# Graph layer with two edge sums: half of the first sum's edges scattered with add to DRAM, the other sums by sorted tiles

**Profiler page.** One profiled execution on the slowest core, in us unless ns is written; L12 is line 12 of the kernel. 1 busy time (PEld: TensorE's weight loads), 2 busy tenths in 40 slices (PEclk: granted clock), 3 DMA queues, 4 the chain that ended last, 5 costly groups with the idle time before them and its releaser, 6 DMA issues.

```text
span 3168.1 us, 63445 instructions
## 1 busy us (share of the span) xinstructions
PE 2506.4 (79%) x12081; PEld 1826.5 (58%) x12081; DVE 2657.1 (84%) x5673; ACT 2005.1 (63%) x5317; POOL 1880.3 (59%) x1875
## 2 busy tenths in 40 slices
PE   1687399889978997898796799889988999877653
PEld 1454266556655665666585566556656666655443
DVE  6888899999998999999874599999999996655556
ACT  1243488668867875887414688668866887766234
POOL 0113677777777777677303477777777777777100
PEclk6788699999999999999997899999999999999887
DMA  4000233343343334333345433353354336334312
GB/s 132 1 0 0 68 98 99 88 99 97 99 91 97 98 96 95 93 99 93 74 138 163 131 104 103 92 104 98 99 82 108 99 99 103 105 105 99 59 33 91
DMA packets 129267, 287.77 MB, mean 91 GB/s; under 512 B 31200, under 2 KB 59798, under 8 KB 129174
## 3 DMA queue, kind: packets, MB, share of 16 engines
q0 software_dynamic: 84480, 230.80, 29.3%
q1 hardware_dynamic: 42918, 53.84, 5.3%
q10 hardware_dynamic: 1776, 2.23, 0.2%
HBM read 260.68 MB, written 26.06 MB: 91 GB/s over the span
## 4 chain that ended last, share of the span: by engine, by line
issue 29%; DVE 25%; PE 20%; DVEq 19%; DMA 3%; ACT 2%; POOL 2%; ACTq 0%; POOLq 0%; SPq 0%
PE bank L1081 19%; DVEq L876 13%; DVE agg L884 10%; DVE ohr L830 5%; DVE mov L639 5%; DMA ring<-g_table,idx_all 2%; DVEq L884 2%; DVEq L883 1%; DVEq L829 1%; DVE cum L755 1%; ACT dist L536 1%; POOL dist L414 1%; POOL oh L411 1%; POOL ring L424 1%; DMA ring<-x_scratch 1%
## 5 line engine op out<-in xcount | busy, mean ns | idle before, releaser
L1081 PE MATMUL bank<-oh,ring 128*128 128x256 f32 x7040 | 1856.0, 396 | 242.0 <-DVE agg L884 123.0
L1081 PEld LDWEIGHTS bank<-oh,ring 128*128 128x128 f32 x7040 | 1239.4, 193 | 517.2 <-issue 251.5
L884 DVE TENSOR_TENSOR agg<-bank,agg 128x512 f32 x1760 | 1202.9, 683 | 188.4 <-PE bank L1081 123.2
L424 POOL DMA_INDIRECT ring<-in_edge_attr,idx_all x880 | 899.2, 1022 | 327.7 <-issue 187.2
L424 POOL DMA_INDIRECT ring<-g_table,idx_all x880 | 862.7, 980 | 298.1 <-issue 183.7
L549 ACT ACTIVATE oh<-dist 128x256 f32<-128x256 f32 x1760 | 645.8, 407 | 277.5 <-PE bank L1081 230.7
L830 DVE SCALAR_TENSOR_TENSOR ohr<-iota,cst 125x256 f16<-125x256 f16 x1600 | 744.6, 477 | 83.9 <-PE bank L1081 67.9
L536 ACT ACTIVATE dist<-iota,nlst 128x256 f32<-128x256 f32 x1760 | 746.7, 494 | 15.0 <-ACT nlst L530 2.4
L1081 PE MATMUL bank<-mov,ohr 125*128 125x220 f16 x1920 | 343.9, 262 | 132.5 <-DVE mov L639 125.5
L542 ACT ACTIVATE smov<-iota,scst 125x220 f16<-125x220 f16 x560 | 236.7, 469 | 204.9 <-PE bank L1081 201.8
L1081 PEld LDWEIGHTS bank<-mov,ohr 125*128 125x128 f16 x1920 | 141.8, 98 | 342.1 <-DVE mov L639 291.9
(11 more groups left out here) (178 smaller groups left out, 1655.0 us busy)
## 6 DMA issues: line engine op xcount, KB each, us to landing
ring<-in_edge_attr,idx_all POOLq DMA_INDIRECT x880
ring<-g_table,idx_all POOLq DMA_INDIRECT x880
x_scratch<-ring SPq DMA_DIRECT2D x25, 256.0 KB, 2.0
ring<-x_scratch SPq DMA_DIRECT2D x25, 256.0 KB, 3.4
y_scratch<-ring SPq DMA_DIRECT2D x25, 256.0 KB, 2.4
g_table<-ring SPq DMA_DIRECT2D x25, 256.0 KB, 2.2
pre<-y_scratch SPq DMA_DIRECT2D x25, 256.0 KB, 2.6
agg<-in_x SPq DMA_DIRECT2D x4, 1536.0 KB
```

Source lines behind the costliest of these rows:

```text
L424: gp.indirect_dma_start(out=ring_rows[:, b, j, :], out_offset=None, in_=table, in_offset=bass.IndirectOffsetOnAxis(ap=idx_all[:, t:t + 1], ...
L884: dve.tensor_tensor(to, pt[j][:, :], to, ALU.add).then_inc(s_acc, 1)
L1081: return pe.matmul(o, l, r, start=start, stop=stop, skip_group_check=skip)
```

**Timings so far.**

- time, median of 3 executions: 3173.61 us (3171.76 to 3182.1)
- the profiled execution's own time: 3170.11 us
- its span in the profile: 3168.1 us
- TensorE busy (matmul): 2506.4 us, 79% of the span
- VectorE busy: 2657.1 us, 84%
- ScalarE busy: 2005.1 us, 63%
- GpSimd busy: 1880.3 us, 59%
- DMA, mean: 91 GB/s
- chain that ended last, by engine: issue 29%, VectorE 25%, TensorE 20%, VectorE's queue 19%

**Reference program.**

```python
agg = jnp.zeros_like(x).at[src].add(edge_attr)          # first edge sum: 100,000 rows of 256 into 6,250
w = softmax(scores, axis=-1)                             # one value a head: weights of the first layer
h = relu(concatenate([h, agg, x_with_cond], axis=1) @ W1.T + b1)
x = x + h @ W2.T + b2
...
ht = relu(relu(layernorm(x)) @ W1 + b1)
msg = sigmoid(w * ht[src] + b_param)
fsum = segment_sum(msg, dst, num_segments=6250)          # second edge sum
out = relu(normalize(concatenate([ht, c(fsum)], axis=1) @ Wn + bn))
```

**Change tried.** The first half of the edges (50,000, groups 0 and 1 of the first sum) is no longer sorted and no longer summed in windows. It is read in order in 100 blocks of 500 edges (four tiles of 125). For each tile VectorE and TensorE find the rows that have the same source node, TensorE sums them into the first of them, ScalarE copies the product to SBUF, and GpSimd adds the 125 rows to DRAM by an indirect DMA with add; rows that aren't the first go to spare rows behind the nodes. Four DRAM copies take turns, and each waits for its last add to land; they are set to zero at the start. The first two sorts run during these blocks, some five sort steps a block, together with the first layer's norm and softmax, for which `x` is now read in chunks instead of held whole, with the softmax laid out by nodes (128 nodes by 2x8 heads) and not by heads. Six groups of sorted tiles are left, two of the first sum and four of the second; four of them run beside a sort. A sort step (a column, a step of the finish or of the ranks) now goes with each tile, with the ranks of the next sort one step to every four columns. In the dense stage after the first sum ScalarE's queue reads the four copies of each chunk (1 MB), GpSimd adds them in three operations, TensorE transposes the sum, and VectorE adds it to `agg`. The loops over blocks, tiles and the fold are written out, so that offsets other than `agg`'s are constants.

```diff
-SORTS = 2 * GROUPS
+SPREAD = 2
+G1 = GROUPS - SPREAD
+SORTS = G1 + GROUPS
...
+FINAL_STEPS = 6
+JOBS = COLS + LAG + 1 + FINAL_STEPS + len(TAIL_STEPS)
+AHEAD = (RANK_STEPS + SPREAD * JOBS)
+OFFS = SPREAD + 1
+EB = 4
+EBLK = EB * KP
+EBLKS = SPREAD * EG // EBLK
+ETILES = EB * EBLKS
+BJOBS = -(-AHEAD // EBLKS)
+COPIES = 4
+AROWS = NBLK * P
...
+            def edge_load(b):
+                if b >= ESLOTS:
+                    sp.wait_ge(s_m1, 2 * (b - ESLOTS) + 2)
+                sp.dma_start(edge_ring[K, b % ESLOTS, :, :],
+                             a["edge_attr"][b * EBLK:(b + 1) * EBLK, :].rearrange("(p j) f -> p j f", j=EB)
+                             ).then_inc(s_el[b % ESLOTS], 16)
+
...
+            for t in range(ETILES):
+                b, j, r = t // EB, t % EB, t % COPIES
+                if j == 0:
+                    gp.wait_ge(s_ix, b + 1)
+                if j % 2 == 0:
+                    gp.wait_ge(s_mg, t // 2 + 1)
+                if t < COPIES:
+                    gp.wait_ge(s_zf[r], 16)
+                else:
+                    gp.wait_ge(s_sa[r], 16 * (t // COPIES))
+                gp.indirect_dma_start(out=aggc_dram[r][:, :], out_offset=bass.IndirectOffsetOnAxis(ap=idx1[K, b, j:j + 1], axis=0),
+                                      in_=merged[K, t // 2 % MSLOTS, (t % 2) * D:(t % 2 + 1) * D], in_offset=None,
+                                      compute_op=ALU.add).then_inc(s_sa[r], 16)
...
+            for n in range(NW):
+                c0, c1, c2, c3 = fold[n % 2]
+                gp.wait_ge(s_fc[n % 2], 16 * COPIES * (n // 2 + 1))
+                gp.tensor_tensor(c0, c0, c1, ALU.add).then_inc(s_fa, 1)
+                gp.tensor_tensor(c2, c2, c3, ALU.add).then_inc(s_fa, 1)
+                gp.wait_ge(s_fa, 3 * n + 2)
+                gp.tensor_tensor(c0, c0, c2, ALU.add).then_inc(s_fa, 1)
...
+            def merged_out(h):
+                act.wait_ge(s_m1, h + 1)
+                if h >= MSLOTS:
+                    for t in (2 * (h - MSLOTS), 2 * (h - MSLOTS) + 1):
+                        act.wait_ge(s_sa[t % COPIES], 16 * (t // COPIES + 1))
+                act.copy(merged[K, h % MSLOTS, :], (pA, pB)[h % 2][K, :]).then_inc(s_mg, 1)
+
...
+            def fold_load(n):
+                if n >= 2:
+                    act.wait_ge(s_ft, n - 1)
+                for r in range(COPIES):
+                    act.dma_start(fold[n % 2][r].rearrange("p (j f) -> p j f", j=2), copies[r][n]).then_inc(s_fc[n % 2], 16)
+
...
+            def sort_job(k):
+                if k < RANK_STEPS:
+                    rank_step(0, first, k)
+                    return
+                sig, u = job_of(k)
+                if u < COLS:
+                    column(sig, u)
+                    if sig + 1 < SORTS and u % EVERY == 0 and u // EVERY < COLLECT_STEP:
+                        rank_step(sig + 1, first, u // EVERY)
+                    return
+                u -= COLS + LAG + 1
+                if 0 <= u < FINAL_STEPS:
+                    finalize_step(sig, first, u)
+                elif u >= FINAL_STEPS and sig + 1 < SORTS:
+                    rank_step(sig + 1, first, TAIL_STEPS[u - FINAL_STEPS])
+
+            def tiles(group):
+                dve.wait_ge(s_off, group + 1)
+                for tau in range(group * TILES, (group + 1) * TILES):
+                    at = table_at(tau)
+                    off = dve.value_load(off_all[0:1, at:at + 1], min_val=0, max_val=(NW - 1) * CH)
+                    k = tile_job(tau)
+                    if k is not None:
+                        sort_job(k)
+                    to = agg[:, bass.ds(off, CH)]
+                    dve.wait_ge(s_mm, BODY + tau + 1)
+                    dve.wait_ge(s_acc, TB + tau)
+                    dve.tensor_tensor(to, pt[tau % TB][:, :], to, ALU.add).then_inc(s_acc, 1)
+
...
+            def find_same(b):
+                dve.wait_ge(s_sr, b + 1)
+                if b >= QSLOTS:
+                    dve.wait_ge(s_m1, 2 * (b - QSLOTS) + 2)
+                for j in range(EB):
+                    r = dve.scalar_tensor_tensor(out=same[K, b % QSLOTS, j, :], in0=pt[1][K, j * KP:(j + 1) * KP],
+                                                 scalar=skey[K, j, b:b + 1], in1=low[K, 0:KP],
+                                                 op0=ALU.is_equal, op1=ALU.mult, accum_out=seen[K, j, b:b + 1])
+                r.then_inc(s_same, 1)
+
+            def first_rows(b):
+                dve.wait_ge(s_same, b + 1)
+                dve.scalar_tensor_tensor(out=firsts[K, :, b], in0=seen[K, :, b], scalar=1.5, in1=dcol[K, :, b],
+                                         op0=ALU.is_lt, op1=ALU.mult).then_inc(s_first, 1)
+
+            def targets(b):
+                dve.wait_ge(s_first, b + 1)
+                ts(idx1[K, b, :], firsts[K, :, b], trash[K, :], None, ALU.add).then_inc(s_ix, 1)
+
...
+            def scores(n):
+                dve.wait_ge(s_sc, n + 1)
+                sc, d = soft[:, 2, n % 2, :].rearrange("p (j h) -> p j h", j=2), soft[:, 0, n % 2, :]
+                dve.scalar_tensor_tensor(out=sc, in0=pt[0][:, 0:2 * HEADS].rearrange("p (j h) -> p j h", j=2),
+                                         scalar=float(DH) ** -0.5, in1=sbias[:, :, :], op0=ALU.mult, op1=ALU.add).then_inc(s_scv, 1)
+                dve.wait_ge(s_scv, n + 2)
+                dve.tensor_tensor(d, soft[:, 2, n % 2, :], soft[:, 2, n % 2, :], ALU.subtract).then_inc(s_d, 1)
+
...
+            for b in range(EBLKS):
+                n, last = chunk_of(b), after_chunk(b)
+                jobs = block_jobs(b)
+                half = len(jobs) // 2
+                if last is not None:
+                    weights(last)
+                for k in jobs[:half]:
+                    sort_job(k)
+                if b + 1 < EBLKS:
+                    find_same(b + 1)
+                    first_rows(b + 1)
+                for k in jobs[half:]:
+                    sort_job(k)
+                if b + 1 < EBLKS:
+                    targets(b + 1)
+                for c in (2 * b, 2 * b + 1):
+                    if c < NW:
+                        stats(c)
+                if b == (NW + 1) // 2:
+                    dve.wait_ge(s_bn0, NW)
+                    ln_coefs(1)
+                if n is not None:
+                    scores(n)
+
             dve.wait_ge(s_z, 1)
...
+            def fold_in(n):
+                dve.wait_ge(s_ft, n + 1)
+                at = agg[:, n * CH:(n + 1) * CH]
+                dve.tensor_tensor(at, (pA, pB)[n % 2][:, :], at, ALU.add).then_inc(s_fe, 1)
+
...
+            def key_rows(b):
+                if b:
+                    pe.wait_ge(s_same, b)
+                for j in range(EB):
+                    key = key16.bitcast(F16)[K, j, b:b + 1].to_broadcast([KP, KP])
+                    r = mm(pt[1][K, j * KP:(j + 1) * KP], key, ident16[K, 0:KP], True, True)
+                r.then_inc(s_sr, 1)
+
+            def sum_rows(b):
+                pe.wait_ge(s_el[b % ESLOTS], 16 * (b // ESLOTS + 1))
+                pe.wait_ge(s_same, b + 1)
+                for j in range(EB):
+                    h = 2 * b + j // 2
+                    if j % 2 == 0 and h >= 2:
+                        pe.wait_ge(s_mg, h - 1)
+                    r = mm((pA, pB)[h % 2][K, (j % 2) * D:(j % 2 + 1) * D], same[K, b % QSLOTS, j, :],
+                           edge_ring[K, b % ESLOTS, j, :], True, True)
+                    if j % 2:
+                        r.then_inc(s_m1, 1)
+
...
+            def fold_transpose(n):
+                pe.wait_ge(s_fa, 3 * n + 3)
+                if n >= 2:
+                    pe.wait_ge(s_fe, n - 1)
+                for j in range(2):
+                    for k in range(KD):
+                        r = pe.transpose((pA, pB)[n % 2][:, k * WIN + j * P:k * WIN + (j + 1) * P],
+                                         fold[n % 2][0][:, j * D + k * P:j * D + (k + 1) * P], ident[:, :])
+                r.then_inc(s_ft, 1)
+
...
```

More of the change, by code:

```diff
@@ L124, in gnn_program @@
         y0_dram = nc.dram_tensor("y0_scratch", (NW, P, CH), F32).ap()
+        aggc_dram = [nc.dram_tensor(f"agg_copy{r}", (AROWS, D), F32).ap() for r in range(COPIES)]
         g_dram = nc.dram_tensor("g_table", (NBLK * P, D), F32).ap()
@@ L308, in _, with x_norm @@
             sp.dma_start(bnbc[:, :], a["bn"].partition_broadcast(P)).then_inc(s_w3, 16)
-            def rows_of(t, c):
-                return t[c * WIN:(c + 1) * WIN, :].rearrange("(j p) f -> p j f", p=P)
-            sp.wait_ge(s_mm, BODY + GROUPS * TILES)
+            def x_norm(n):
+                if n < CHB:
+                    sp.wait_ge(s_bn0, NW)
+                else:
+                    sp.wait_ge(s_tp, n - CHB + 1 + CHB)
+                x_rows(n)
+            for b in range(EBLKS):
+                for n in (2 * b + CHB, 2 * b + CHB + 1):
+                    if n < NW:
+                        x_stat(n)
+                if b + ESLOTS < EBLKS:
```

(233 more changed lines are left out.)

578 lines of the change are left out of this document (257 added, 321 removed).

**Outcome.** Slower: a run takes 6.3% more time than it did.

The kernel after takes 3379.11 us (median of eight executions, 3372.3 to 3386.26), the kernel before 3178.08 us beside it: 1.063 times as long, interval 1.061 to 1.065. The change made it slower by some 200 us. The profiled execution took 3370.04 us, its span is 3368.3 us.

A forecast was written before the change was run, and what follows sets the result against it. VectorE was taken to bound the sorted groups and the blocks at the start. In us, 3174 - 627 (groups) - 50 (sort steps) + 400 (start) + 45 (fold) gave about 2940; predicted 2925, range 2780 to 3150.

The forecast's parts named there:

- the price of a scatter-add: Blocks at the start: GpSimd's 400 scatter issues at the gather's 1.02 us each need 410 us.
- The forecast's other condition: Blocks at the start: the scatter issues fit if an add lands within about 6 us with four in flight.
- The rest of the blocks: Start: VectorE's work 520 us, 630 to 650 us with waits; 55 us of set-up; tiles begin near 720 us.
- The tiles: Tiles of both sums: replacing two groups takes away some 627 us, evenly spread sort steps and cheaper loops about 50 us.
- The fold: Dense stage after the first sum: GpSimd adds, 1 MB of reads and four transposes add 45 us over 25 chunks.
- the start: Before the first gather: the blocks move the beginning of the tiles from 320 us to near 720 us, plus 400 us.
- The other side: Blocks: an indirect add reads and writes each DRAM row, 2.7 us not 1.5; blocks 1080 us, kernel 3370 us; slower 0.13.

**Why the forecast was wrong.**

**The step that failed is the price of a scatter-add.** The forecast took GpSimd's issue of an indirect scatter with add to cost what an indirect gather had cost, 1.02 us, so that 400 of them would need 410 us and hide behind VectorE's 520 to 650 us. In the trace one took 1.99 us at the median and 2.03 us in the mean, 813 us in all, with 0.30 us between one and the next and further waits: GpSimd bounded the 100 blocks at the start, and the last scatter-add was issued at 1107 us. The tiles began at 1125 us and not near 720. The forecast's other condition, that an add lands within about 6 us with four in flight, was at its edge (6.4 us at the median), and GpSimd's waits on it were 73 us.

**The main cause of the slowdown, shown.** With the scatter-adds left out the kernel took 2942.87 us and the tiles began at 691.5 us; with them it takes 3379 us, against 3178 us before the change. So the scatter-adds, with the waits and the traffic that hang on them, cost 436 us; all else in the change won 241 us against the 3183.63 us of the kernel before in the same session. The 436 us fall into three parts, by runs that add one thing at a time: 86 us for 400 plain indirect writes of 128 rows (3028.57 us), 162 us for the add (3190.22 us), and 189 us for having 125 rows instead of 128 (3379 us). The parts depend on the order in which they are added: with plain writes of 125 rows the kernel took 3131.52 us, so that the row count alone makes 103 us there and the add then 248 us. Nothing of GpSimd's time for an issue lies in the direction of the transfer: a plain scatter of 128 rows held it for 0.96 us, a gather of 128 rows for 0.95 us. The 86 us of the plain writes are therefore not the issue (430 of the 715 us from the first scatter to the last); GpSimd waited 120 us there for writes to land, but what the 86 us are made of was not tried.

**The row count made the loss.** With 128 rows in each scatter-add, three of them zeros into spare rows, the kernel took 3190.22 us beside 3183.63 us of the kernel before, no difference that one execution can tell. 125 rows take 416 packets with the add and 128 without; 128 rows take 144 and 48. With the add, 125 rows have three row packets fewer and 275 more packets under 512 B for each scatter (110000 over 400), 272 in all. That fits five engines with 25 rows each and eleven others with 25 small packets each (5 x 25 = 125, 11 x 25 = 275), and the plain writes fit it too, with 77 more small packets, 11 x 7; the views don't name the engine of a packet, so the split is an inference from the counts. The Trainium skill, in "DMA: Bandwidth & Descriptors", section "Why a DMA increments its semaphore by 16 and not by 1", says that a DMA is spread over the largest number of engines up to 16 that divides the size of the slowest dimension on both of its sides. By that rule, as an estimate, it would be 5 for 125 rows and 16 for 128. The packet counts of this case fit that, though no view shows the engines.

**The add's price is GpSimd's and the DMA engines'.** At 128 rows it raised the issue from 0.96 to 1.54 us and the packets from 48 to 144, and DMA time too: the shares of q0, GpSimd's DMA queue, less the 709 us (24.1% of 2941.0 us) that the gathers take, leave 0.37 us of all 16 engines for a plain scatter and 1.2 us for one with add. With 125 rows and add it is 1.2 us as well, so the row count's price with the add is in GpSimd's issue and not in the engines' time. The Trainium skill, in "DMA: Bandwidth & Descriptors", section "Anatomy of one DMA — SWDGE (gpsimd) path", calls descriptor generation a small part of the fixed cost of one DMA and the receipt of the last write most of it. For a stream of 400 the measurement decides otherwise: GpSimd's 1.5 to 2 us an issue set the pace with the add, and the waits for landed adds were worth 41 us when eight adds of 128 rows were let into flight instead of four.

**What the forecast had right.** The rest of the blocks: it put the beginning of the tiles near 720 us with scatters hidden, and without them it was 691.5 us (its own terms, 630 to 650 us and 55 us of set-up, come to 685 to 705 us). The tiles: it put 677 us on the two groups that fell away and on sort steps spread evenly, and 664 us were measured (1223 to 587 us in the first sum, 1150 to 1122 us in the second; the second gave 28 us where these rates come to some 47). The fold: 45 us forecast, 60 us measured (the dense stage went from 244 to 304 us), where GpSimd's three adds of 1.27 to 1.44 us a chunk stood behind reads of the copies for 65 us in all. The sum was wrong by one term, the start: 400 us forecast, 804 us measured.

**The other side, named and passed over.** The forecast said that at 2.7 us an add the kernel would take 3370 us, and gave all slower outcomes 13%. From first to last the scatter-adds came 2.63 us apart. That the time was right is in part luck, for the reason was another: it was to be the read and write of each row in DRAM, but a scatter-add took 1.2 us of all 16 DMA engines, and 813 us of issues with 98 us between them fill most of the 1051 us from the first scatter-add to the last. No row of the trace before showed an indirect DMA with add or one of 125 rows, and the price of the nearest row, a gather of 128, was taken for theirs; a range that rests on such a step should be open to twice the price.

**What to carry to other kernels.**

An indirect DMA with add is not priced by a gather: here one of 128 rows of 1 KB held GpSimd for 1.54 us against 0.95 us, and 400 of them made GpSimd the bound of a stage that was otherwise done in 630 us. Fill an indirect DMA up to 128 rows, with zero rows to spare places if need be: 128 rows instead of 125 took 0.45 us off each and 189 us off the kernel. Only these two counts were tried, so which others are as cheap is not shown. When a change moves work to an engine that was idle, price its new operation by the worst case that the rows leave open, for that engine may then set the pace, as GpSimd did here.

**What the runs showed of the hardware that was not expected.**

- Three rows fewer made a transfer dearer, not cheaper: 1.19 us and 128 packets for a plain scatter of 125 rows, 0.96 us and 48 packets for one of 128.
- An add in the DMA made one packet for each row out of one for each four (144 against 48 packets for 128 rows, 16 of them under 512 B in either case, by the counts with the scatters and without), and took three times the DMA engines' time (1.2 against 0.37 us of all 16), while landing grew only from 4.8 to 6.0 us.
- TensorE's granted clock was lower where it waited more: 0.74 in the mean over 120 to 1100 us, between its levels of 1.2 and 2.4 GHz, when TensorE was busy for 554 of 980 us, against 0.98 (nearly all at 2.4 GHz) in the tiles of the first sum with 493 of 587 us. Without the scatter-adds the blocks' 2656 matmuls kept it busy for 438 us at 0.87, with them for 566 us at 0.73 (2660 matmuls).
